# Sandwich layer, FFN part: output projection and the FFN's first slice issued as one program

**Profiler page.** The page is one execution under the profiler, slowest core; times in us unless marked ns, Lnnn a source line. Parts: engine busy times, 40 slices in busy tenths (PEclk is TensorE's granted clock), DMA queues, the critical chain, the costliest instruction groups (busy, mean ns, idle before and its releaser), DMA issues.

```text
span 1066.3 us, 20783 instructions; the slowest of 8 cores (1047.1 to 1066.3 us)
## 1 busy us (share of the span) xinstructions
PE 917.1 (86%) x6324; PEld 550.7 (52%) x6324; DVE 783.1 (73%) x1357; ACT 543.6 (51%) x1107; POOL 134.1 (13%) x154
## 2 busy tenths in 40 slices
PE   0497959999999767774497999999999999999986
PEld 0243425555556323331375757758485775848532
DVE  2593568888886476776487959979797997979763
ACT  1216227877889355665474625729083562908300
POOL 2230100000000165655000000000000000000000
PEclk9998969999999889787698999999999999999988
DMA  9859599999972327455562620202021020102021
GB/s 187 156 146 268 105 252 255 247 254 267 253 250 81 134 74 220 157 167 161 205 226 80 218 60 21 81 16 70 15 80 21 22 80 18 63 1 80 2 79 40
DMA packets 74670, 136.33 MB, mean 128 GB/s; under 512 B 38338, under 2 KB 42690, under 8 KB 74564
## 3 DMA queue, kind: packets, MB, share of 16 engines
q1 hardware_dynamic: 55668, 126.52, 37.9%
q0 software_dynamic: 18896, 8.49, 7.0%
HBM read 118.31 MB, written 25.17 MB: 135 GB/s over the span
## 4 chain that ended last, share of the span: by engine, by line
PE 48%; DVE 1%; issue 1%; DVEq 0%; ACT 0%; POOLq 0%; POOL 0%; ACTq 0%
PE pA L1027 22%; PE pM L1064 20%; PE pC L1042 6%; PE pC L1053 0%; DVE apar L1242 0%; DVE Hi L1217 0%; DVE x2re L1187 0%; DVE x4b L1193 0%; DVE H2q L1211 0%; DVE st L1174 0%; PE pC L1048 0%; ACT Hs L1118 0%; PE pC L1049 0%; DVE sxB L1292 0%; DVEq L972 0%
## 5 line engine op out<-in xcount | busy, mean ns | idle before, releaser
L1027 PE MATMUL pA<-x3w,w1r 128*128 128x258 bf16 x2048 | 260.1, 277 | 4.2 <-POOL x3w L1141 4.2
L1064 PE MATMUL pM<-B2all,H2q 128*128 128x512 fp8e4 x1024 | 227.6, 382 | 5.2 <-DVE x4b L1193 5.1
L1027 PEld LDWEIGHTS pA<-x3w,w1r 128*128 128x128 fp8e4 x2048 | 200.3, 98 | 37.5 <-issue 4.4
L1064 PEld LDWEIGHTS pM<-B2all,H2q 128*128 128x128 bf16 x1024 | 100.6, 98 | 125.0 <-issue 9.7
L422 ACT ACTIVATE Ex<-pS,negC 128x384 bf16<-128x384 f32 (+1 forms) x256 | 129.1, 565 | 33.6 <-PE pS L320 33.3
L1105 ACT CAST Ab<-pA 128x258 bf16<-128x258 f32 x256 | 95.0, 374 | 92.9 <-PE pA L1027 82.7
L1242 DVE TENSOR_REDUCE apar<-Hs 128x256 f32<-128x2048 f32 x32 | 117.5, 3670 | 9.0 <-ACT Hs L1118 7.9
L1108 ACT ACTIVATE Hs<-pA,cws 128x256 f32<-128x256 f32 x96 | 46.1, 480 | 109.8 <-DVE Hi L1217 109.8
L1118 ACT ACTIVATE Hs<-pC,cbs,mwc 128x256 f32<-128x256 f32 x160 | 91.6, 573 | 15.5 <-DVE Hi L1217 9.2
L766 PE MATMUL po<-wvs,aT 128*128 128x512 bf16 x256 | 74.2, 442 | 11.9 <-ACT aT L783 11.7
L1042 PE MATMUL pC<-Ab,diag 128*128 128x256 bf16 x480 | 79.2, 273 | 0.9 <-DVE sxB L1292 0.7
(11 more groups left out here) (135 smaller groups left out, 1285.8 us busy)
## 6 DMA issues: line engine op xcount, KB each, us to landing
wst<-w1t SPq DMA_DIRECT2D x64, 512.0 KB, 6.5
wst<-w2t SPq DMA_DIRECT2D x32, 512.0 KB, 5.8
xin<-x SPq DMA_DIRECT2D x16, 512.0 KB, 4.9
xre<-x SPq DMA_DIRECT2D x16, 512.0 KB, 5.2
x2sp<-x2f SPq DMA_DIRECT2D x16, 512.0 KB, 5.7
x2re<-w2t SPq DMA_DIRECT2D x16, 512.0 KB, 5.0
x4b<-w2t SPq DMA_DIRECT2D x16, 512.0 KB, 5.1
x2re<-x2sp SPq DMA_DIRECT2D x16, 512.0 KB, 5.1
```

Of the source, the lines that this page charges most:

```text
L1027: ins = e.matmul(pA[n % 3][:, 0:258], w1r[:, d * DH + h * 128:d * DH + (h + 1) * 128], x3w[s % 2][:, d * 260 + 1:d * 260 + 259], start=(d ...
L1064: ins = e.matmul(pM[i * 2 + ofs][:, :], H2q[sm % 2][:, h * TS + i * 128:h * TS + (i + 1) * 128], w2r[:, h * D + ofs * 512:h * D + (ofs + 1 ...
```

**Starting point.**

| What (slowest core, us) | |
|---|---|
| PE / DVE / ACT busy over the span | 86% / 73% / 51% |
| first and last projection product start | 355.2, 492.2 |
| first w1 product of slice 0 | 522.0 |
| busy from 440 to 460: PE, DVE, ACT, POOL of 20.00 | 15.27, 14.57, 13.46, 13.00 |
| busy from 560 to 580: PE, DVE, ACT of 20.00 | 13.36, 12.56, 7.03 |
| granted clock, 440 to 460 / 500 to 520 / 600 to 700 | 0.83 / 0.50 / 1.00 |
| one half of a projection (8 products + bias) at full clock | 388.88 to 391.10 |
| eight transposes at full clock | 0.61 |
| tile copy out of `ptrO` by ACT (L783), mean | 1.02 |
| Silu out of `pC` (L1118), mean | 0.573 |
| VectorE's last maximum of slice 0, start; it had waited 4.64 | 568.72 |
| first w2 product / row statistics after its first half | 621.7 / 635.75 |

**Reference program.**

```python
x = x + _layernorm(attn(_layernorm(x)))      # attn ends in: out @ wo + bo
x = x + _layernorm(ffn(_layernorm(x)))

def ffn(x):                                  # bit_linear: tokens to 8-bit steps, weights to -1, 0, 1
    h = bit_linear(x, w1)                    # 1024 -> 4096
    h = depthwise_conv1d(h, conv_w, conv_b)  # three taps along the tokens
    h = silu(h)
    return bit_linear(h, w2)                 # 4096 -> 1024; per token scale 127 / max|h|
```

**Change tried.** Projection and slice 0 become one program, without a meeting of the engines between them. From tile 6 on, three chunks of slice 0 stand in each tile's turn, on TensorE and on ScalarE. The transposes share one bank `ptr`, in place of four; slice 0 has two banks of `pA` in place of three. `x3q`, `q16` and `dqs` have one buffer instead of two. The x3 tiles of slices 0 and 1 are copied straight into `x3w`. Three `x` tiles are loaded ahead of the loop. The tile memory `tm` of the projection is later taken over by `Hi`, `t16f`, `x2re`, `x4b` and half of `H2q`; so the w2 pieces are loaded once the projection's tiles are through, and all 64 sign steps stand in slice 1, behind the quantisation of slice 0.

```diff
+    ptr = pA[2].ap().bitcast(BF16)
+    wst4 = [x2re[0], x2re[1], x4b[0], x4b[1]]     # x2re, x4b now lie in tm
+    FT = 6
+    def bank(n):
+        return n % 2 if n < HCH else n % 3
...
# sync
+            e.wait_ge(s_xc, NT)
+            e.wait_ge(s_q16, NT)
             for k in range(HCH):                    # the w2 pieces
...
# tensor
+            def first_slice():
+                a_chunk(0)
+                a_chunk(1)
+                for h in range(HCH):
+                    if h + 2 < HCH:
+                        a_chunk(h + 2)
+                    conv_chunk(h)
+                    yield
+            first = first_slice()
+            o_transpose(0)
+            for t in range(NT + 3):
+                if t < NT:
+                    project(t)
+                if t + 1 < NT:
+                    o_transpose(t + 1)
+                if t >= FT:
+                    next(first, None)
+                if t >= 3:
+                    x3_transpose(t - 3)
+                if t >= FT:
+                    next(first, None)
+                    next(first, None)
...
+            e.wait_ge(s_y, NT)
+            a_chunk(HCH)
+            a_chunk(HCH + 1)
+            for s in range(1, NS):
...
# scalar
+            def chunks(k):                          # k evictions and k Silus
+                for _ in range(2 * k):
+                    next(first, None)
+            o_evac(0)
+            for t in range(NT + 3):
+                if t + 1 < NT:
+                    o_evac(t + 1)
+                if t >= FT:
+                    chunks(1)
+                if t >= 3:
+                    x3_evac(t - 3)
+                if t >= FT:
+                    chunks(1)
+                if 1 <= t <= NT:
+                    centre(t - 1)
+                if t < NT:
+                    project_norm(t)
+                if t >= FT:
+                    chunks(1)
+                if 2 <= t < NT + 2:
+                    x3_scale(t - 2)
...
# vector
+            for t in range(NT + 2):
+                if t < NT:
+                    o_stats(t)
+                if 1 <= t <= NT:
+                    x2_stats(t - 1)
+                if t < NT:
+                    o_bias(t)
+                if t >= 2:
+                    x3_quant(t - 2)
+                if t == FT + 4:
+                    absmax(0, 0)
+                if t == FT + 7:
+                    absmax(0, 1)
+                if t == FT + 10:
+                    absmax(0, 2)
+            absmax_first3()
+            absmax(0, 3)
+            token_max(0)
+            token_scale(0)
+            quantise(0)
+            signs = w2_signs()
+            for s in range(1, NS):
...
                     for g in range(3):
-                        for _ in range(11):
+                        for _ in range((28, 20, 16)[g]):
                             next(signs, None)
                         absmax(s, g)
```

More of the change, by code:

```diff
@@ L625, in build_nc @@
     xhr = xh.ap().rearrange("p (t k c) -> p t k c", t=NT, k=2)
+    RA = 12
+    Ab = [sb(ffnw, f"Ab_{i}", [128, 258], BF16) for i in range(RA)]
+    Hs = sb(ffnw, "Hs", [128, HCH * TS], F32)
+    apar = sb(ffnw, "apar", [128, 4 * TS], F32)
+    amx = sb(ffnw, "amx", [128, TS], F32)
+    borow = sb(ffnw, "borow", [2, D], BF16)
+    bo2, bolo = Hs[0:2, 0:D], Hs[0:2, D:2 * D]
+    bohi = Hs[0:2, 2 * D:2 * D + D // 2].bitcast(BF16)
+    tm = sb(ffnw, "tm", [128, 11264], F32)
+    xre = [tm[:, i * D:(i + 1) * D] for i in range(3)]
@@ new lines, in build_nc @@
+    x2f = [tm[:, 3072 + i * D:3072 + (i + 1) * D] for i in range(3)]
+    xcn = [tm[:, 6144 + i * D:6144 + (i + 1) * D] for i in range(2)]
+    aT = [tm[:, 8192 + i * 512:8704 + i * 512].bitcast(BF16) for i in range(2)]
+    q16 = tm[:, 9216:9728].bitcast(I16)
+    x3q = tm[:, 9728:10240].bitcast(BF16)
+    x3st = [tm[:, 10240 + i * 512:10752 + i * 512].bitcast(BF16) for i in range(2)]
+    Hi = [tm[:, i * 512:(i + 1) * 512].bitcast(I16) for i in range(3)]
+    dgr = tm[:, 1536:1792]
+    sxB = tm[:, 1792:2048]
@@ new lines, in build_nc @@
+    t16f = [tm[:, 2048 + i * 512:2560 + i * 512].bitcast(I16) for i in range(2)]
+    x2re = [tm[:, 3072 + i * D:3072 + (i + 1) * D] for i in range(2)]
+    x4b = [tm[:, 5120 + i * D:5120 + (i + 1) * D] for i in range(2)]
+    H2q = [wvs.ap(), tm[:, 7168:11264].bitcast(BF16)]
+    wst4 = [x2re[0], x2re[1], x4b[0], x4b[1]]
+    st12 = sb(ffnw, "st12", [128, 12], F32)
+    agA = [sb(ffnw, f"agA_{i}", [128, 2], F32) for i in range(2)]
+    veA = [sb(ffnw, f"veA_{i}", [128, 1], F32) for i in range(2)]
@@ new lines, in build_nc @@
+    rsA = [sb(ffnw, f"rsA_{i}", [128, 1], F32) for i in range(2)]
+    nbA = [sb(ffnw, f"nbA_{i}", [128, 1], F32) for i in range(2)]
+    agB = [sb(ffnw, f"agB_{i}", [128, 2], F32) for i in range(3)]
+    veB = [sb(ffnw, f"veB_{i}", [128, 1], F32) for i in range(3)]
+    rsB = [sb(ffnw, f"rsB_{i}", [128, 1], F32) for i in range(3)]
+    amx1 = sb(ffnw, "amx1", [128, 1], F32)
+    qsc = sb(ffnw, "qsc", [128, 1], F32)
+    dqs = sb(ffnw, "dqs", [128, 1], F32)
+    mh4 = sb(ffnw, "mh4", [128, 1], F32)
@@ new lines, in build_nc @@
+    ones1 = sb(ffnw, "ones1", [2, 128], BF16)
+    vmx = sb(ffnw, "vmx", [128, 2], F32)
+    vrc = sb(ffnw, "vrc", [128, 2], F32)
+    sg = [sb(ffnw, f"sg_{i}", [128, 2], F32) for i in range(3)]
+    sg2 = [sb(ffnw, f"sg2_{i}", [128, 2], F32) for i in range(3)]
+    st24 = sb(ffnw, "st24", [128, 24], F32)
+    ag4 = sb(ffnw, "ag4", [128, 4], F32)
+    vae = sb(ffnw, "vae", [128, 2], F32)
+    mhalf = sb(ffnw, "mhalf", [128, 2], F32)
+    rsq = sb(ffnw, "rsq", [128, 2], F32)
+    rrn = sb(ffnw, "rrn", [128, 2], F32)
@@ L626, in build_nc @@
+    nbn = sb(ffnw, "nbn", [128, 2], F32)
+    pA = [ps(ffnw, f"pA_{i}", [128, 512], F32) for i in range(3)]
+    pC = ps(ffnw, "pC", [128, 512], F32)
+    pM = [ps(ffnw, f"pM_{i}", [128, 512], F32) for i in range(4)]
+    ptr = pA[2].ap().bitcast(BF16)
     s_x3l = sems("s_x3l", 2)
     s_w1, s_dg, s_bo = sem("s_w1"), sem("s_dg"), sem("s_bo")
[L629 to L657, removed]
@@ L886, in build_nc @@
-    st4.close()
-    bwo.close()
-    st5 = contextlib.ExitStack()
-    RA = 12
-    Ab = [sb(st5, f"Ab_{i}", [128, 258], BF16) for i in range(RA)]
-    Hs = sb(st5, "Hs", [128, HCH * TS], F32)
-    Hi = [sb(st5, f"Hi_{i}", [128, 4 * TS], I16) for i in range(3)]
-    H2q = [sb(st5, f"H2q_{i}", [128, HCH * TS], BF16) for i in range(2)]
-    apar = sb(st5, "apar", [128, 4 * TS], F32)
-    amx = sb(st5, "amx", [128, TS], F32)
-    vmx = sb(st5, "vmx", [128, 2], F32)
-    vrc = sb(st5, "vrc", [128, 2], F32)
@@ L900, in build_nc @@
-    dgr = sb(st5, "dgr", [128, TS], F32)
-    sxB = sb(st5, "sxB", [128, TS], F32)
-    sg = [sb(st5, f"sg_{i}", [128, 2], F32) for i in range(3)]
-    sg2 = [sb(st5, f"sg2_{i}", [128, 2], F32) for i in range(3)]
-    st24 = sb(st5, "st24", [128, 24], F32)
-    ag4 = sb(st5, "ag4", [128, 4], F32)
-    vae = sb(st5, "vae", [128, 2], F32)
-    mhalf = sb(st5, "mhalf", [128, 2], F32)
-    rsq = sb(st5, "rsq", [128, 2], F32)
-    rrn = sb(st5, "rrn", [128, 2], F32)
-    nbn = sb(st5, "nbn", [128, 2], F32)
@@ L911, in build_nc @@
-    x4b = [sb(st5, f"x4b_{i}", [128, D], F32) for i in range(2)]
-    x2re = [sb(st5, f"x2re_{i}", [128, D], F32) for i in range(2)]
-    pA = [ps(st5, f"pA_{i}", [128, 512], F32) for i in range(3)]
-    pC = ps(st5, "pC", [128, 512], F32)
-    pM = [ps(st5, f"pM_{i}", [128, 512], F32) for i in range(4)]
     s_x2l = sems("s_x2l", 2)
     s_out = sems("s_out", 2)
-    wst4 = [x2re[0], x2re[1], x4b[0], x4b[1]]
-    t16f = [sb(st5, f"t16f_{i}", [128, 1024], I16) for i in range(2)]
     s_w2ld = sems("s_w2ld", 4)
@@ L970, in tap, with x3_dst @@
         return cws[:, 3 * h + k:3 * h + k + 1]
+    def x3_dst(t):
+        return x3w[t // 2].ap().rearrange("p (c n) -> p c n", n=260)[
+            :, :, 2 + (t % 2) * 128:2 + (t % 2 + 1) * 128]
     with nc.Block() as blk:
@@ L974, in _, with xre_load, w1_load, x2_store @@
         def _(e):
+            def xre_load(t):
+                e.dma_start(out=xre[t % 3], in_=dx[t * 128:(t + 1) * 128, :]).then_inc(s_xre[t % 3], 16)
+            def w1_load(d):
+                e.dma_start(out=w1r[:, d * DH:(d + 1) * DH], in_=dw1f[:, d * DH:(d + 1) * DH]
+                            ).then_inc(s_w1, 16)
+            def x2_store(t):
+                e.wait_ge(s_x2, t + 1)
+                e.dma_start(out=dx2[t * 128:(t + 1) * 128, :], in_=x2f[t % 3]).then_inc(s_x2st[t % 3], 16)
+            def x3_store(t):
+                e.wait_ge(s_x3ev, t + 1)
+                e.dma_start(out=dx3t[t, :, :], in_=x3st[t % 2]).then_inc(s_x3st[t % 2], 16)
             def x3_load(s):
@@ L994, in out_store @@
                     e.wait_ge(s_x4, 2 * t + 2)
-                    e.dma_start(out=dout[t * 128:(t + 1) * 128, :], in_=x4b[i][:, :]
-                                ).then_inc(s_out[i], 16)
+                    e.dma_start(out=dout[t * 128:(t + 1) * 128, :], in_=x4b[i]).then_inc(s_out[i], 16)
```

(277 more changed lines are left out.)

273 lines of the change are left out of this document (28 added, 245 removed).

**After the run.** Slower: a run takes 2.0% more time than it did.

The changed kernel takes 1092.35 us, median of 4 runs (1086.96 to 1097.23). Its ratio to the kernel before is 1.0198, with a 95% interval from 1.0101 to 1.0295: about 21 us slower, and anything from 11 to 32 us fits. The medians, 1092.35 and the 1068.41 of the page before, lie 23.9 us apart. (The ratio and the 1068.41 leave out a fourth, disturbed run of the kernel before, which took 1159.04 us.) The execution that was profiled is the slowest of the four, 1097.23 us, and the span of its slowest core is 1095.7 us.

What follows compares the result with a forecast made beforehand. The prediction saw no engine full until slice 0's scale, hand-overs holding the projection, and TensorE full from 600 us on. Losses of 7 (later scale), 13.5 (stall) and 2 (w2 lag) made 22 us: 1090 us, range 1068 to 1107.

Steps and rivals of the forecast that it cites:

- Both mechanisms of the forecast: Merged loop: each chunk tied to ScalarE's order through one `pC`; slice 1: all 64 sign steps behind slice 0's quantisation, stalling TensorE.
- a turn of about 15 us: Merged loop from tile 6 on: serial steps of one turn add to 14.1 us, with hand-overs about 15.
- a scale of slice 0 about 7 us later: End of the merged stage: scale of slice 0 near 584 us, 7 us later than before.
- ten turns: Merged loop: ten tiles at 15 us each, within 202 us for all sixteen tiles.
- the six tiles ahead of them: Start of the merged stage: six tiles at 8.6 us each, within 202 us for all sixteen tiles.
- the rest: End of the merged stage: last tiles' quantisation, last maxima and start of slice 1 add 27 us.
- The signs: Slice 1: 64 steps take 43 us behind 12 us of quantisation; with three maxima, to 67 us after the scale.
- a stall of 13.5 us: Slice 1, after the first half of w2 products: TensorE wants the token maximum at 59 us, it ends at 72.5.
- Its own row: Profile row of the kernel before, cited as [rows 3]: four sign steps take 2.53 us.
- a few us more: w2 loads in slice 1: the pieces, with four buffers, may lag by this much; 2 us in the sum.
- The strongest way to the other side: Merged loop: ScalarE and TensorE overlap better, turns 11.5 us; ten tiles save 35 us, signs cost 15, time about 1055.

**Why the prediction was right.**

The forecast was 1090 us, about 2% slower, and 1092.35 us was measured (ratio 1.0198). The main cause, as the runs show: the sign steps of w2 and the loads that feed them were pushed behind the quantisation of slice 0, in front of the w2 products, and the merged stage (projection and slice 0 in one) won nothing to pay for it. With half of the sign steps and their loads left out, the changed kernel took 1066.71 us, 0.9996 of the kernel before.

Both mechanisms of the forecast hold; the sizes of its terms miss in both directions, so that the sum came out close is in part luck. Stretches below are medians over the 8 cores where nothing else is said. The merged stage goes from the first projection product to the scale of slice 0 (VectorE's copy of the slice's token scale), the second stretch from there to the scale of slice 1.

- **The merged stage comes out even.** The forecast was a turn of about 15 us, serial through ScalarE, because the convolution of a turn's third chunk waits for the one bank `pC`, whose Silu stood behind the tile's centring and norm; and a scale of slice 0 about 7 us later. Measured: turns of 13.4 us at full clock and 14.2 on average in the slowest core, 217.8 us for the stage against 216.9 before. The mechanism was right: with ScalarE's third step moved ahead of centring and norm, and nothing else changed, a turn took 11.6 us and the kernel 1071.27 us. The size was too high: ten turns were put at 150 us and took 136.1, the six tiles ahead of them at 52 and took 54.2, the rest at 27 and took 30.1. The 7 us were counted from the 221.6 us that the slowest core had taken before; the slowest core after took 226.3, 4.7 more, and only the median core comes out at 0.9.
- **What the overlap was worth.** With no chunk between the tiles the stage took 213.7 us and the kernel 1085.08. So all that is new in that stage but the interleaving is worth 3 us (216.9 - 213.7), and the interleaving in its written order gave 4 us back. TensorE's pauses were filled, but with waits of the same size inside the chunks.
- **The signs.** The forecast let 64 steps stand where 31 had stood, gave 43 us for them, and a stall of 13.5 us at the first half of the w2 products. Its own row, four steps in 2.53 us, gives 40.5 us for 64 steps, and with that a stall of 11.0. With the loads of w2 cut to an eighth, which leaves the steps alone, TensorE waited 11.0 us there, and the second stretch grew by 14.0 us over before: the other 3 us are products that ran partly at the half clock after the wait (18 of them took 6.39 us against 4.05), a cost that the forecast did not have. The mechanism is right, and the 13.5 comes close to the 14.0 because the two misses cancel.
- **The loads.** The forecast put "a few us more", 2 in the sum, on the four buffers; the runs show 9.9 us: with the loads cut to an eighth the second stretch fell from 87.1 to 77.2. This is the most mis-sized term. Four pieces are there when the steps begin; the other 28 fall into the stretch where VectorE wants one every 1.27 us (2.53 for two). With four in flight, landing in a median of 5.8 us, one comes every 1.45 us at best, or 4 x 0.524 MB / 5.8 us = 362 GB/s. At that pace the lag would be about 28 x 0.18 = 5 us, an estimate from these numbers; the slowest core's sign steps waited 9.3 us for loads, the eight cores' 8.3 to 12.4, and the measured mean from 595 to 618 us was 274 GB/s. Why the loads stayed below the pace of the landing time is open. The Trainium skill, "HBM Reference", section "Specifications (TRN2)", gives about 358 GB/s to each core when both cores of a pair stream. The rate from the landing time lies near that and the mean of the stretch below it; single slices of 0.6 us in it went up to 413 GB/s, so no run here shows 358 as a limit.
- **Misses that cancelled.** The forecast added 7 + 13.5 + 2 = 22.5 us (it wrote 22). The stretches of the median core show 0.9 + 14.0 + 9.9 = 24.8, the ratio of the times 21, their medians 23.9. The stage was priced 6 us too dear on that count, the loads 8 us too cheap.
- **The strongest way to the other side**, turns of 11.5 us by a better overlap and a time of 1055, did not happen in this order of ScalarE's work. The run with the third step ahead shows that the turn was one move away, but not the time: with turns of 11.6 us it came to 1071.27. The stage won 16.6 us on the changed kernel and not 35, since that kernel's turns had not been 15 us long, and the second stretch still cost 22.5 us over before (85.7 against 63.2), not 15.

The profile shows where the stretch was lost, in the windows of the changed kernel's slowest core (window, busy us and instructions of PE, PEld, DVE, ACT, POOL, granted clock, DMA share, GB/s):

```profile
595.00:618.00 23.00, 22.94 (x189) 16.95 (x188) 18.16 (x29) 15.80 (x35) 0.00 (x0) 1.00 0.85 274
618.00:638.00 20.00, 18.50 (x119) 10.89 (x117) 16.76 (x22) 6.65 (x15) 0.00 (x0) 1.00 0.92 287
638.00:655.00 17.00, 7.10 (x20) 1.56 (x18) 14.99 (x19) 0.00 (x0) 0.00 (x0) 0.69 0.56 201
```

TensorE is full until 618 us, has its waits from 639 us on, and in the last window it works 7.10 of 17 us, VectorE 14.99: VectorE, with the loads behind it, sets the pace.

**What to carry to other kernels.**

When a stage moves forward in time, look at what used its idle engines before: slice 0 had hidden 33 sign steps and their loads in pauses of VectorE and the queues, and taking over the tile memory pushed them to where TensorE was full. When two loops are woven together over one shared bank, write down the turn as a chain over all engines, in the order each engine will run it; a step that only feeds the shared bank belongs ahead of steps that nobody waits for soon. And price loads that move into a shorter stretch by landing time over buffers in flight, against the pace of their user. A wait of TensorE costs more than its length: here 17.5 us of waits were followed by products that took about 5.6 us longer.

**What the runs showed of the hardware that was not expected.**

The clock of TensorE made the cores differ. In the changed kernel three cores took 223.3 to 226.8 us for the merged stage, the other five 217.3 to 217.9; the slowest core's turns were 13.4 us where the granted clock stayed at 1.00 and 16.3 where products ran at the half clock (481.80 - 465.54; eight products of 512 columns took 3.62 us there and 1.89 in the turn before), and from 410 to 545 us its clock was 0.92 on average, with TensorE busy 97.03 of 135 us. The two levels are 1.2 and 2.4 GHz. The waits of a turn do not tell the two kinds of core apart: core 0 had the same three in a turn, 1.15, 1.22 and 1.72 us, and a granted clock of 1.00 from 440 to 530 us, where the slowest core had 0.94. In the runs with half of the signs and with small loads, which have the same stage, again three cores took 221.7 to 223.0 us and the others 217.6 to 218.6. With the turns cut to 11.6 us, where the wait of 1.72 us is gone, the slowest core had a clock of 1.00 in every 20 us from 440 to 520, and all eight cores lay within 200.6 to 202.1 us. That the shorter waits, and not something else in the order, kept the clock up on all cores was not tried by itself, and which cores lose it is open.

The stall in slice 1 carried such a cost as well. In the kernel before, the second scale came 4.6 us after the row statistics of the first half (635.75 to 640.35); in the changed kernel it came 7.6 us after (663.16 to 670.75), since the 18 products between ran mostly at the half clock after TensorE had waited 7.66 us. The granted clock was 0.50 from 664 to 668 us, 0.90 in the two us behind and 1.00 from 670 on, with TensorE busy without a pause from 664. The Trainium skill, "TensorE: Matmul & The Clock Gate", section "What's actually happening", says that the throttled state is the default and activity releases it; these rows agree. With half of the signs left out TensorE did not wait there, and the 18 products took 4.05 us, as in the kernel before.
